# A Ln and Exp division with a Newton step in both layers' WKV, and the first layer's WKV one unit further ahead

## The chip, the cores and the metric

The program runs on one core of a Trainium2 chip. The metric is the device time of one execution in microseconds (us). TensorE (PE), VectorE (DVE), ScalarE (ACT), GpSimd (POOL) and the DMA queues each work through their own list of instructions in order and meet only at semaphores.

## What is computed

Two layers work on x of 4 x 512 tokens x 512 channels. Both begin with a bidirectional WKV in float32, whose key and value are the same tensor k:

```
ek = exp(min(k, 30));  ekv = ek * k;  euk = exp(min(u + k, 30))
num = scan(ekv) + reversed_scan(ekv) - ekv + euk * k
den = scan(ek)  + reversed_scan(ek)  - ek  + euk
out = sigmoid(x) * num / max(den, 1e-8) * (0.8 + 0.2 * tf)
```

Here `tf` is one number per batch entry and a scan is `a = a * decay + in` over the 512 tokens. The first layer sends its result through a shared SwiGLU feed-forward and through the best 2 of 16 SwiGLU experts. The second layer sends its own through a feed-forward with ternary weights (silu, gelu, layer norm). Each layer adds its result to x.

## The kernel before

The kernel has three long stages, each with one written list of work for every engine.

**Shared stage (lines 274 to 690).** A unit u is one batch entry b and one block c of 128 channels, `u = 4 * b + c`; there are 16. The engines run over b from 0 to 4 and c from 0 to 3. In step u the shared feed-forward of batch entry b-1 runs beside the WKV of later units: two of its six hidden tiles at each c from 0 to 2, and at c = 3 the four down products. The lists in step u, before the change:

- DVE: `prep_dve(u+2)` clips k twice (L214, L215). `mix_dve(u+1)` does the four scans (L244, L247), joins them (L251), adds the u terms (L255), multiplies the clipped denominator by `1 + exp(-x)` (L259), takes the reciprocal (L262) and writes `mixed` (L266), one of two buffers. Then `hidden` makes two tiles (L518, L522), which wait for ACT's tanh.
- ACT: `x_hi(u)` copies `mixed` (L448) and its transpose (L452). `prep_act(u+2)` does Exp of both clipped keys (L221, L223) and then, when x has landed, Exp(-x) and +1 (L225, L227). At b = 1 come two `sum_abs` over raw weights (L478), at b = 0 the copies of up to four shared weight pieces (L496). Then the tanh of two tiles (L460), their copies (L467), two more `sum_abs` at b = 1, and at c = 3 the four evictions of the down products (L473).
- POOL: `x_lo(u)` (L386), `prep_pool(u+2)` (L232, L234), at b = 0 the low parts of the same pieces (L428), and the low parts of the hidden tiles (L392).
- SP issues every load from one queue. `load(u)` brings x of unit u and k of unit u+1; it waits until unit u-2 has been mixed. The 14 pieces go through 4 staging buffers, so piece n waits for the low part of piece n-4. `load(n // 4 + 2)` stands behind pieces 3, 7 and 11. The loads of a batch entry stand ahead of the stores of the shared output.

**Expert stage (lines 696 to 1110).** 47 blocks of 128 rows go through gathered experts; the second layer's WKV is spread over them, one unit over three blocks (parts 0, 1 and 2). In a block ACT does `a_hi` (L866), splits new up weights (L887), does the tanh (L917), `b_hi`, the eviction, and splits new down weights (L895). At part 2 it first waits for a rounded weight piece (L1008), and closes with the ternary copy (L931) and the Exps of the next unit. DVE does `a_lo` (L953), the `early` part of the WKV, `hidden` (L962, L967), `b_lo` (L957) and the `late` part. Its reciprocal (L1031) is the late part 2, its product (L987) the early part 0. POOL makes the low parts of the weights (L844, L848) and works through one expert's up weights, then its down weights.

**Final stage.** It does the second layer's feed-forward over 16 row tiles, and the change leaves it alone.

## Time and profile before

| what | value |
|---|---|
| three runs | 1116.66, 1119.1, 1121.54 us; median 1119.1 |
| the profiled execution | 1120.05 us, of which 1118.3 us are the span |
| mean granted clock of TensorE | 0.893 |
| busy in the span | PE 799.5, DVE 917.1, ACT 525.4, POOL 452.7 us |

The span is what the engines' records cover; the remaining 1.75 us of the execution lie around it. The shares of busy time are averages over three stages with different limits, so they have to be read stage by stage.

### The profile page before, as it was taken

How to read it: one execution, taken by the hardware profiler on the slowest of the kernel's cores; microseconds unless marked ns; L12 is line 12 of the kernel's file. 1: busy time of each engine (PE TensorE's matmuls, PEld its weight loads, DVE VectorE, ACT ScalarE, POOL GpSimd, SP SyncE). 2: the span in 40 equal slices, each digit the busy share in tenths (PEclk: the TensorE clock that was granted, in tenths of full speed). 3: DMA queues.
4: the chain of work that ended last, by engine and by line, in shares of the span. 5: the costliest groups of instructions: out<-in, count | busy, mean ns of one | idle time of the engine just before them, and what ended most of it. 6: DMA issues, size and time to landing. Idle time of an engine off the chain costs nothing. (4 is left out here: it accounts for less than half of the span.)

```text
span 1118.3 us, 15391 instructions
## 1 busy us (share of the span) xinstructions
PE 799.5 (71%) x3948; PEld 610.0 (55%) x3949; DVE 917.1 (82%) x971; ACT 525.4 (47%) x858; POOL 452.7 (40%) x352
## 2 busy tenths in 40 slices
PE   1018859778999589949849769889834667678765
PEld 1017637557676477849749658778722333333332
DVE  6999994986831189989989979999926999999885
ACT  3335533323211344543534525454314888888884
POOL 3863313413257442453271554464044444552210
PEclk9999879889999899978969869999956799998998
DMA  3327662320034835544553555564157344431111
GB/s 119 99 78 240 231 216 76 132 85 1 20 123 170 281 118 173 192 130 165 185 157 134 176 169 166 169 211 157 39 191 185 74 97 103 104 91 42 38 38 38
DMA packets 66217, 145.81 MB, mean 130 GB/s; under 512 B 7731, under 2 KB 7731, under 8 KB 65907
## 3 DMA queue, kind: packets, MB, share of 16 engines
q1 hardware_dynamic: 56438, 120.02, 32.2%
q0 software_dynamic: 9728, 25.17, 8.8%
q8 instruction: 24, 0.39, 0.1%
q14 instruction: 27, 0.22, 0.1%
HBM read 103.75 MB, written 41.42 MB: 130 GB/s over the span
## 5 line engine op out<-in xcount | busy, mean ns | idle before, releaser
L1081 PE MATMUL ps<-wuh,ah 128*128 x376 | 138.1, 367 | 68.6 <-POOL wul L844 65.0
L844 POOL TENSOR_TENSOR wul<-rawu,wuh 128x704 f32 (+1 forms) x64 | 117.1, 1859 | 124.0 <-ACT wuh L887 124.0
L1081 PE MATMUL ps<-wul,ah 128*128 x376 | 131.2, 349 | 0.0
L1081 PE MATMUL ps<-wuh,al 128*128 x376 | 131.0, 348 | 0.0
L1081 PEld LDWEIGHTS ps<-wuh,ah 128*128 128x128 f32 x376 | 79.5, 211 | 78.8 <-issue 78.6
L848 POOL TENSOR_TENSOR wdl<-rawd,wdh 128x512 f32 (+3 forms) x48 | 68.5, 1454 | 95.1 <-ACT wdh L895 95.1
L1411 PE MATMUL ps_i<-wq,xqT 128*128 128x512 bf16 x256 | 76.1, 464 | 35.8 <-DVE pre L1358 34.7
L917 ACT ACTIVATE gatev<-ps 128x352 f32<-128x352 f32 x47 | 21.6, 460 | 130.5 <-DVE piece L1008 59.3
L1081 PEld LDWEIGHTS ps<-wul,ah 128*128 128x128 f32 x376 | 79.6, 212 | 0.1
L648 PE MATMUL ps_u<-xh,s13h 128*128 128x512 f32 (+1 forms) x192 | 79.6, 415 | 0.0
L1081 PEld LDWEIGHTS ps<-wuh,al 128*128 128x128 f32 x376 | 79.4, 211 | 0.0
L648 PE MATMUL ps_u<-xl,s13h 128*128 128x512 f32 (+1 forms) x192 | 78.1, 407 | 0.0
L648 PE MATMUL ps_u<-xh,s13l 128*128 128x512 f32 (+1 forms) x192 | 77.9, 406 | 0.0
L628 PE MATMUL ps_t<-ident,mixed 128*128 128x128 f32 x64 | 13.5, 347 | 85.9 <-DVE mixed L266 85.9
L392 POOL TENSOR_TENSOR hl<-hf,hh 128x512 fp32r<-128x512 f32 (+1 forms) x24 | 32.7, 1366 | 96.5 <-ACT hh L467 96.4
L887 ACT ACTIVATE wuh<-rawu 128x704 f32 (+1 forms) x64 | 48.4, 787 | 49.2 <-DMA rawu<-w 48.2
L1411 PEld LDWEIGHTS ps_i<-wq,xqT 128*128 128x128 bf16 x256 | 28.3, 115 | 78.7 <-issue 61.4
L1454 PE MATMUL ps_z<-wq,hqT 128*128 128x512 bf16 x256 | 61.4, 395 | 13.5 <-ACT hqT L1248 13.5
L1094 PE MATMUL ps_o<-wdh,bh 128*128 x141 | 60.9, 432 | 4.8 <-DVE bl L957 4.7
L518 DVE SCALAR_TENSOR_TENSOR th<-th,ps_u 128x512 f32<-128x512 f32 (+1 forms) x24 | 16.4, 683 | 57.5 <-ACT th L460 57.5
L661 PE MATMUL ps_y<-s2h,hh 128*128 128x512 f32 x96 | 43.9, 457 | 27.1 <-ACT y_sb L473 26.5
L1222 POOL TENSOR_TENSOR rstd<-msv,half 128x1 f32<-128x1 f32 x16 | 13.9, 870 | 111.1 <-ACT msv L1273 111.1
(214 smaller groups left out, 2400.6 us busy)
## 6 DMA issues: line engine op xcount, KB each, us to landing
rawu<-w SPq DMA_DIRECT2D x64, 352.0 KB, 4.1
rows_in<-xslots SPq DMA_DIRECT2D x47, 256.0 KB, 3.5
yslots<-y_sb SPq DMA_DIRECT2D x47, 256.0 KB, 2.4
xslots<-zero SPq DMA_DIRECT2D x9, 1280.0 KB, 6.9
k_in<-kT SPq DMA_DIRECT2D x32, 256.0 KB, 3.0
raw<-wp SPq DMA_DIRECT2D x16, 512.0 KB, 4.7
rawd<-w SPq DMA_DIRECT2D x32, 256.0 KB, 4.4
piece<-wp SPq DMA_DIRECT2D x16, 512.0 KB, 5.2
```

The costliest lines, as they stand in the source:

```text
L392: pool.tensor_tensor(hl[0:r, f], hf[0:r, f % 2], f32(hh[0:r, f]), ALU.subtract).then_inc(s["h_lo"], 1)
L518: dve.scalar_tensor_tensor(out=th[0:r, f % 2], in0=th[0:r, f % 2], scalar=1.0, in1=ps_u[0:r, f % 2, 0], op0=ALU.add, op1=ALU.mult).then_in ...
L648: last = pe.matmul(ps_u[0:r, f % 2, w], l_, r_[:, b % 2, c], start=(c == 0 and i == 0), stop=(c == CK - 1 and i == 2))
L661: last = pe.matmul(ps_y[:], l_, r_, start=(f == 0 and i == 0), stop=(f == SFT - 1 and i == 2))
L844: pool.tensor_tensor(buffer(wul, n, j), rawu[:, j], f32(buffer(wuh, n, j)), ALU.subtract).then_inc(s["pool_lo"], 1)
L848: pool.tensor_tensor(buffer(wdl, n, j)[0:r], rawd[0:r, j], f32(buffer(wdh, n, j)[0:r]), ALU.subtract).then_inc(s["pool_lo"], 1)
L887: act.activation(buffer(wuh, n, j), rawu[:, j], ACT.Copy).then_inc(s["wu_hi"], 1)
L917: act.activation(gatev[:], ps_1[:, p, 0:F], ACT.Tanh, scale=0.5).then_inc(s["tanh"], 1)
L1081: last = pe.matmul(ps[:, p, 0:F], l_[:, p, c], r_, start=(c == 0 and k == 0), stop=(c == CK - 1 and k == 2))
L1094: last = pe.matmul(ps_o[:], l_[0:r, p, f], r_, start=(f == 0 and k == 0), stop=(f == FT - 1 and k == 2))
L1411: pe.matmul(ps_i[:, n * C:(n + 1) * C], xqT[:, t % 2, c], w1q[:, 2 * c + n // 2, (n % 2) * C:(n % 2 + 1) * C], start=c == 0, stop=False)
L1454: last = pe.matmul(ps_z[:], hqT[:, k], w2q[:, k // 2, (k % 2) * C:(k % 2 + 1) * C], start=k == 0, stop=k == IK - 1)
```

## The change

The reciprocal on DVE leaves both layers. ACT computes `y = exp(-ln(den))`, and DVE applies one Newton step folded with the output factor: `(den * y - 2) * (num * y * factor)`, with a negated factor. In the first layer the sigmoid becomes `0.5 * (1 + tanh(x / 2))`. DVE's step u is now `scan(u+2)`, `divide(u+1)`, `prep(u+3)`, `sum(u+2)`, and then the hidden tiles as before. Cut to its core:

```diff
...
-                dve.tensor_scalar(ev[:, p, 1], k_in[:, p], 30.0, None, ALU.min).then_inc(s["k_clipped"], 1)
+                wait(dve, s["mixed_ready"], u - 1)
+                dve.tensor_scalar(ev[:, p, 1], k_in[:, p], 30.0, None, ALU.min).then_inc(s["clipped"], 1)
                 dve.tensor_scalar(uv[:, p, 1], k_in[:, p], wu_sb[:, 1, u % CK:u % CK + 1], 30.0,
-                                  ALU.add, ALU.min).then_inc(s["uk_clipped"], 1)
+                                  ALU.add, ALU.min).then_inc(s["clipped"], 1)
...
             def prep_act(act, u):
                 p = u % 2
-                act.wait_ge(s["k_clipped"], u + 1)
+                act.wait_ge(s[f"x_in{p}"], landed(u))
+                act.activation(x_in[:, p], x_in[:, p], ACT.Tanh, scale=0.5).then_inc(s["gate"], 1)
+                act.wait_ge(s["clipped"], 2 * u + 1)
                 act.activation(ev[:, p, 1], ev[:, p, 1], ACT.Exp).then_inc(s["ek_ready"], 1)
-                act.wait_ge(s["uk_clipped"], u + 1)
+                act.wait_ge(s["clipped"], 2 * u + 2)
                 act.activation(uv[:, p, 1], uv[:, p, 1], ACT.Exp).then_inc(s["eu_ready"], 1)
-                act.wait_ge(s[f"x_in{p}"], landed(u))
-                act.activation(x_in[:, p], x_in[:, p], ACT.Exp, scale=-1.0).then_inc(s["ex"], 1)
-                act.wait_ge(s["ex"], 2 * u + 1)
-                act.activation(x_in[:, p], x_in[:, p], ACT.Copy, bias=1.0).then_inc(s["ex"], 1)
+            def invert_act(act, u):
+                p = u % 2
+                act.wait_ge(s["step"], 3 * u + 3)
+                act.activation(ev[:, p, 1], fw[:, p, 1], ACT.Ln).then_inc(s["inv"], 1)
+                act.wait_ge(s["inv"], 2 * u + 1)
+                act.activation(ev[:, p, 1], ev[:, p, 1], ACT.Exp, scale=-1.0).then_inc(s["inv"], 1)
...
-            def mix_dve(dve, u):
-                b, c, p = u // CK, u % CK, u % 2
-                d = decay[:, 0, b, c:c + 1]
+            def scan_dve(dve, u):
+                p = u % 2
                 held = ps_d[:, u:u + 1].to_broadcast([P, T])
-                steps = 8
                 dve.wait_ge(s["ev_ready"], u + 1)
-                wait(dve, s["mixed_ready"], u)
+                wait(dve, s["mixed_ready"], u - 1)
+                wait(dve, s["step"], 3 * u - 2)
...
+                                           ALU.mult, ALU.add).then_inc(s["scan"], 1)
+            def sum_dve(dve, u):
+                b, c, p = u // CK, u % CK, u % 2
+                dve.wait_ge(s["scan"], 4 * u + 4)
+                dve.scalar_tensor_tensor(out=fw[:, p, :, 0:T - 1], in0=bw[:, :, 1:T], scalar=decay[:, 0, b, c:c + 1],
+                                         in1=fw[:, p, :, 0:T - 1], op0=ALU.mult, op1=ALU.add).then_inc(s["step"], 1)
                 dve.wait_ge(s["uv_ready"], u + 1)
...
-                dve.scalar_tensor_tensor(out=fw[:, 1], in0=fw[:, 1], scalar=1e-8, in1=x_in[:, p],
-                                         op0=ALU.max, op1=ALU.mult).then_inc(s["step"], 1)
-                dve.wait_ge(s["step"], steps * u + 7)
-                dve.reciprocal(fw[:, 1], fw[:, 1]).then_inc(s["step"], 1)
...
+                dve.wait_ge(s["step"], 3 * u + 1)
+                dve.tensor_tensor(fw[:, p], fw[:, p], uv[:, p], ALU.add).then_inc(s["step"], 1)
+                dve.wait_ge(s["step"], 3 * u + 2)
+                dve.tensor_scalar(fw[:, p, 1], fw[:, p, 1], 1e-8, None, ALU.max).then_inc(s["step"], 1)
+            def divide_dve(dve, u):
+                b, p = u // CK, u % 2
+                dve.wait_ge(s["inv"], 2 * u + 2)
+                dve.tensor_tensor(uv[:, p, 1], fw[:, p, 1], ev[:, p, 1], ALU.mult).then_inc(s["newton"], 1)
+                dve.scalar_tensor_tensor(out=fw[:, p, 0], in0=fw[:, p, 0], scalar=half_out[:, b:b + 1], in1=ev[:, p, 1],
+                                         op0=ALU.mult, op1=ALU.mult).then_inc(s["newton"], 1)
+                dve.wait_ge(s["newton"], 3 * u + 2)
+                dve.scalar_tensor_tensor(out=fw[:, p, 0], in0=uv[:, p, 1], scalar=-2.0, in1=fw[:, p, 0],
+                                         op0=ALU.add, op1=ALU.mult).then_inc(s["newton"], 1)
+                dve.wait_ge(s["gate"], u + 1)
                 wait(dve, s["mixed_read"], u - 1)
                 wait(dve, s["x_lo"], u - 1)
...
-            return load, load_k, prep_dve, prep_act, prep_pool, mix_dve
+                dve.wait_ge(s["newton"], 3 * u + 3)
+                dve.scalar_tensor_tensor(out=mixed[:, p], in0=x_in[:, p], scalar=1.0, in1=fw[:, p, 0],
+                                         op0=ALU.add, op1=ALU.mult).then_inc(s["mixed_ready"], 1)
...
                 load(sp, 1)
+                load(sp, 2)
...
                     sp.dma_start(stage[0:rows, n % 4, 0:cols], src).then_inc(s[f"piece_in{n % 4}"], 16)
                     if n in (3, 7, 11):
-                        load(sp, n // 4 + 2)
+                        load(sp, n // 4 + 3)
...
                 for b in range(1, B + 1):
-                    for u in range(5 if b == 1 else CK * b + 3, min(CK * (b + 1) + 3, NUNIT)):
-                        if u in (7, 8, 9, 10):
-                            raw_loads(4 * (u - 7) + 2)
+                    for u in range(6 if b == 1 else CK * b + 4, min(CK * (b + 1) + 4, NUNIT)):
+                        if u in (8, 9, 10, 11):
+                            raw_loads(4 * (u - 8) + 2)
                         load(sp, u)
...
+                for u in range(3):
+                    prep_pool(pool, u)
...
-                        if CK * b + c + 2 < NUNIT:
-                            prep_pool(pool, CK * b + c + 2)
+                        if CK * b + c + 3 < NUNIT:
+                            prep_pool(pool, CK * b + c + 3)
...
                 prep_act(act, 0)
                 prep_act(act, 1)
+                invert_act(act, 0)
+                prep_act(act, 2)
+                invert_act(act, 1)
...
+                        if CK * b + c + 3 < NUNIT:
+                            prep_act(act, CK * b + c + 3)
                         if CK * b + c + 2 < NUNIT:
-                            prep_act(act, CK * b + c + 2)
+                            invert_act(act, CK * b + c + 2)
...
-                mix_dve(dve, 0)
+                scan_dve(dve, 0)
+                sum_dve(dve, 0)
+                scan_dve(dve, 1)
+                divide_dve(dve, 0)
+                prep_dve(dve, 2)
+                sum_dve(dve, 1)
                 for b in range(B + 1):
                     for c in range(CK):
...
-                            prep_dve(dve, u + 2)
+                            scan_dve(dve, u + 2)
                         if u + 1 < NUNIT:
-                            mix_dve(dve, u + 1)
+                            divide_dve(dve, u + 1)
+                        if u + 3 < NUNIT:
+                            prep_dve(dve, u + 3)
+                        if u + 2 < NUNIT:
+                            sum_dve(dve, u + 2)
...
                     if part == 0 and (type(u) is not int or 1 <= u < NUNIT - 1):
                         k_load(u + 1, (p + 1) % 2, False)
-                        piece_load(u + 1, (p + 1) % 2, False)
+                    if part == 1 and (type(u) is not int or 1 <= u < NUNIT - 1):
+                        piece_load(u + 1, p, False)
...
-                    if part == PER - 1:
-                        act.wait_ge(s["rounded"], u + 1)
+                    if part == 0 and not is_first(u):
+                        invert(u - 1)
...
+                    if part == 0 and not is_first(u):
+                        ternary(u - 1, 1 - p)
                     if part == PER - 1:
-                        ternary(u, part_parity(p, part))
...
+                def invert(u):
+                    act.wait_ge(s["step"], 9 * u + 7)
+                    act.activation(bw[:, 0], fw[:, 1], ACT.Ln).then_inc(s["inv"], 1)
+                    act.wait_ge(s["inv"], 2 * u + 1)
+                    act.activation(bw[:, 0], bw[:, 0], ACT.Exp, scale=-1.0).then_inc(s["inv"], 1)
                 def ternary(m, p):
+                    act.wait_ge(s["rounded"], m + 1)
...
                 def finish(u):
-                    dve.wait_ge(s["step"], STEPS * u + 8)
-                    dve.scalar_tensor_tensor(out=ratio[:, ds(u)].rearrange("p a t -> p (a t)"), in0=fw[:, 0],
-                                             scalar=out1[:, ds(u)], in1=fw[:, 1],
-                                             op0=ALU.mult, op1=ALU.mult).then_inc(s["ratio"], 1)
+                    dve.wait_ge(s["inv"], 2 * u + 2)
+                    dve.tensor_tensor(bw[:, 1], fw[:, 1], bw[:, 0], ALU.mult).then_inc(s["step"], 1)
+                    dve.scalar_tensor_tensor(out=fw[:, 0], in0=fw[:, 0], scalar=out1[:, ds(u)], in1=bw[:, 0],
+                                             op0=ALU.mult, op1=ALU.mult).then_inc(s["step"], 1)
+                    dve.wait_ge(s["step"], STEPS * u + 9)
+                    dve.scalar_tensor_tensor(out=ratio[:, ds(u)].rearrange("p a t -> p (a t)"), in0=bw[:, 1],
+                                             scalar=-2.0, in1=fw[:, 0],
+                                             op0=ALU.add, op1=ALU.mult).then_inc(s["ratio"], 1)
...
                 def early(u, p, part):
                     if part == 0:
-                        if not is_first(u):
-                            finish(u - 1)
                         dve.wait_ge(s["exped"], 2 * u + 1)
                         dve.tensor_tensor(ev[:, 0], ev[:, 1], k_in[:, p], ALU.mult).then_inc(s["ev_ready"], 1)
                     if part == 1:
-                        dve.wait_ge(s["step"], STEPS * u + 4)
-                        dve.scalar_tensor_tensor(out=fw[:, :, 0:T - 1], in0=bw[:, :, 1:T], scalar=decay1[:, ds(u)],
-                                                 in1=fw[:, :, 0:T - 1], op0=ALU.mult, op1=ALU.add).then_inc(s["step"], 1)
-                        dve.wait_ge(s[f"w_in{p}"], 8 * (u - p) + 16)
-                        dve.tensor_scalar(piece[p][:], piece[p][:], winv1[:, ds(u)], -1.0, ALU.mult, ALU.max).then_inc(s["scaled"], 1)
+                        for j in range(2):
+                            scan(u, bw, j, True)
                     if part == 2:
-                        dve.wait_ge(s["scaled"], u + 1)
-                        dve.tensor_scalar(piece[p][:], piece[p][:], 1.0, ROUND, ALU.min, ALU.add).then_inc(s["rounded"], 1)
-                        if type(u) is not int or u < NUNIT - 1:
-                            clip(u + 1, 1 - p)
-                def late(u, p, part):
-                    if part == 0:
-                        if not is_first(u):
-                            dve.wait_ge(s["ratio"], u)
-                        dve.wait_ge(s["ev_ready"], u + 1)
-                        for to, back in ((fw, False), (bw, True)):
-                            for j in range(2):
-                                scan(u, to, j, back)
-                    if part == 1:
-                        dve.wait_ge(s["exped"], 2 * u + 2)
-                        dve.tensor_tensor(uv[:, 0], uv[:, 1], k_in[:, p], ALU.mult).then_inc(s["uv_ready"], 1)
                         dve.wait_ge(s["uv_ready"], u + 1)
                         dve.wait_ge(s["step"], STEPS * u + 5)
                         dve.tensor_tensor(fw[:], fw[:], uv[:], ALU.add).then_inc(s["step"], 1)
                         dve.wait_ge(s["step"], STEPS * u + 6)
                         dve.tensor_scalar(fw[:, 1], fw[:, 1], 1e-8, None, ALU.max).then_inc(s["step"], 1)
+                        if type(u) is not int or u < NUNIT - 1:
+                            clip(u + 1, 1 - p)
+                def late(u, p, part):
+                    if part == 0:
+                        if not is_first(u):
+                            finish(u - 1)
+                            dve.wait_ge(s["ratio"], u)
+                        dve.wait_ge(s["ev_ready"], u + 1)
+                        for j in range(2):
+                            scan(u, fw, j, False)
+                    if part == 1:
+                        dve.wait_ge(s["step"], STEPS * u + 4)
+                        dve.scalar_tensor_tensor(out=fw[:, :, 0:T - 1], in0=bw[:, :, 1:T], scalar=decay1[:, ds(u)],
+                                                 in1=fw[:, :, 0:T - 1], op0=ALU.mult, op1=ALU.add).then_inc(s["step"], 1)
+                        dve.wait_ge(s["exped"], 2 * u + 2)
+                        dve.tensor_tensor(uv[:, 0], uv[:, 1], k_in[:, p], ALU.mult).then_inc(s["uv_ready"], 1)
                     if part == 2:
-                        dve.wait_ge(s["step"], STEPS * u + 7)
-                        dve.reciprocal(fw[:, 1], fw[:, 1]).then_inc(s["step"], 1)
+                        dve.wait_ge(s[f"w_in{p}"], 8 * (u - p) + 16)
+                        dve.tensor_scalar(piece[p][:], piece[p][:], winv1[:, ds(u)], -1.0, ALU.mult, ALU.max).then_inc(s["scaled"], 1)
+                        dve.wait_ge(s["scaled"], u + 1)
+                        dve.tensor_scalar(piece[p][:], piece[p][:], 1.0, ROUND, ALU.min, ALU.add).then_inc(s["rounded"], 1)
...
```

## Rows read from the trace of the kernel before

**Rows 1.** Busy time by stretch: us, then each engine, granted clock, DMA share, GB/s

```profile
24.32:87.00 62.68, 10.52 (x48) 10.12 (x48) 61.70 (x47) 22.23 (x39) 43.60 (x26) 1.00 0.33 102
87.00:138.25 51.25, 46.10 (x197) 37.07 (x198) 48.79 (x47) 27.26 (x49) 18.34 (x14) 0.90 0.68 238
138.25:178.32 40.07, 26.34 (x108) 19.55 (x108) 27.11 (x24) 16.57 (x30) 9.92 (x8) 0.83 0.51 176
185.09:218.15 33.06, 28.39 (x123) 21.93 (x122) 32.44 (x32) 11.43 (x20) 12.91 (x11) 0.90 0.19 70
218.15:255.90 37.75, 28.45 (x108) 21.11 (x108) 29.57 (x24) 10.01 (x18) 9.93 (x8) 0.86 0.27 100
...
372.83:823.32 450.49, 357.48 (x1881) 319.72 (x1881) 402.85 (x432) 195.11 (x348) 185.25 (x112) 0.89 0.49 160
```

**Rows 2.** Timeline of DVE, one unit's WKV: start, us, line, what

```profile
153.74 2.33 DVE L244 TENSOR_TENSOR_SCAN fw<-ps_d,ev 128x512 f32<-128x512 f32 x2
155.98 2.31 DVE L247 TENSOR_TENSOR_SCAN bw<-ps_d,ev 128x512 f32<-128x512 f32 x2
158.33 1.28 DVE L251 SCALAR_TENSOR_TENSOR fw<-bw,decay,fw 128x1022 f32<-128x1022 f32 x1
159.72 1.23 DVE L255 TENSOR_TENSOR fw<-fw,uv 128x1024 f32<-128x1024 f32 x1
160.98 0.69 DVE L259 SCALAR_TENSOR_TENSOR fw<-fw,x_in 128x512 f32<-128x512 f32 x1
161.70 3.35 DVE L262 RECIPROCAL fw<-fw 128x512 f32<-128x512 f32 x1
165.09 0.75 DVE L266 SCALAR_TENSOR_TENSOR mixed<-fw,unit_out 128x512 f32<-128x512 f32 x1
```

**Rows 3.** Timeline of ACT at a change of function, near 866 us

```profile
864.46 1.97 ACT L1259 ACTIVATE hid<-ps_i,halfalpha 128x2048 f32<-128x2048 f32 x1
866.45 1.28 ACT L1267 ACT_TABLE_LOAD   x1
```

**Rows 4.** Timeline of POOL and of SP's queue in the first units

```profile
29.33 8.97 POOL L428 TENSOR_TENSOR s13l<-stage,s13h 128x704 fp32r<-128x704 f32 x4
...
31.04 7.61 SPq L349 DMA_DIRECT2D stage<-sw  x4
40.97 0.33 SPq L199 DMA_DIRECT2D x_in<-xT  x1
```

**Rows 5.** The tile x_in: from issue to landing, all 16 loads

```profile
DMA to landing us min/median/max: 2.4/2.7/4.3
```

**Rows 6.** Timeline of ACT, then DVE, in the step from 104.0 to 121.0 us

```profile
104.66 1.04 ACT L478 ACTIVATE junk<-raw 128x1024 bf16<-128x1024 f32 x1
...
112.86 0.58 ACT L460 ACTIVATE th<-ps_u 128x512 f32<-128x512 f32 x1
...
118.33 0.68 DVE L518 SCALAR_TENSOR_TENSOR th<-th,ps_u 128x512 f32<-128x512 f32 x1
```

**Rows 7.** Timeline of ACT where the down products are evicted

```profile
151.08 1.06 ACT L478 ACTIVATE junk<-raw 128x1024 bf16<-128x1024 f32 x1 [3.32 <-DMA raw<-wp]
...
153.40 0.58 ACT L473 ACTIVATE y_sb<-ps_y 128x512 f32<-128x512 f32 x1
...
248.30 0.60 ACT L473 ACTIVATE y_sb<-ps_y 128x512 f32<-128x512 f32 x1 [6.76 <-PE ps_y L661]
```

**Rows 8.** Timeline of DVE, ACT and POOL in the expert stage

```profile
428.36 0.43 DVE L1028 TENSOR_SCALAR fw<-fw 128x512 f32<-128x512 f32 x1
...
430.02 0.46 ACT L917 ACTIVATE gatev<-ps 128x352 f32<-128x352 f32 x1 [4.71 <-DVE piece L1008]
...
432.09 3.34 DVE L1031 RECIPROCAL fw<-fw 128x512 f32<-128x512 f32 x1
432.22 0.62 ACT L858 ACTIVATE ev<-ev 128x512 f32<-128x512 f32 x1
...
637.07 3.71 POOL L848 TENSOR_TENSOR wdl<-rawd,wdh 128x512 f32 x3 [7.44 <-ACT wdh L895]
```

More of the change, by code:

```diff
@@ L93, in build @@
         unit_u = keep("unit_u", [P, B, CK], F32)
+        half_out = weight[:, 0, 0:B]
         wscale = keep("wscale", [P, 2], F32)
@@ L176, in _ @@
                 dve.tensor_scalar(dfac[:], tf[:], 0.5, 0.5, ALU.mult, ALU.add).then_inc(s["tf"], 1)
-                dve.tensor_scalar(ofac[:], tf[:], 0.2, 0.8, ALU.mult, ALU.add).then_inc(s["tf"], 1)
+                dve.tensor_scalar(ofac[:], tf[:], -0.2, -0.8, ALU.mult, ALU.add).then_inc(s["tf"], 1)
+                dve.tensor_scalar(half_out, tf[:], -0.1, -0.4, ALU.mult, ALU.add).then_inc(s["tf"], 1)
                 dve.wait_ge(s["tf"], 3)
@@ L243, in mix_dve @@
                 for j in range(2):
-                    dve.tensor_tensor_scan(fw[:, j], held, ev[:, p, j], 0.0,
-                                           ALU.mult, ALU.add).then_inc(s["step"], 1)
+                    dve.tensor_tensor_scan(fw[:, p, j], held, ev[:, p, j], 0.0,
+                                           ALU.mult, ALU.add).then_inc(s["scan"], 1)
                 for j in range(2):
                     dve.tensor_tensor_scan(bw[:, j, ::-1], held, ev[:, p, j, ::-1], 0.0,
-                                           ALU.mult, ALU.add).then_inc(s["step"], 1)
@@ L249, in mix_dve @@
-                dve.wait_ge(s["step"], steps * u + 4)
-                dve.scalar_tensor_tensor(out=fw[:, :, 0:T - 1], in0=bw[:, :, 1:T], scalar=d, in1=fw[:, :, 0:T - 1],
-                                         op0=ALU.mult, op1=ALU.add).then_inc(s["step"], 1)
-                dve.wait_ge(s["uv_ready"], u + 1)
-                dve.wait_ge(s["step"], steps * u + 5)
-                dve.tensor_tensor(fw[:], fw[:], uv[:, p], ALU.add).then_inc(s["step"], 1)
-                dve.wait_ge(s["step"], steps * u + 6)
@@ L258, in mix_dve @@
-                dve.wait_ge(s["ex"], 2 * u + 2)
-                dve.scalar_tensor_tensor(out=fw[:, 1], in0=fw[:, 1], scalar=1e-8, in1=x_in[:, p],
-                                         op0=ALU.max, op1=ALU.mult).then_inc(s["step"], 1)
-                dve.wait_ge(s["step"], steps * u + 7)
-                dve.reciprocal(fw[:, 1], fw[:, 1]).then_inc(s["step"], 1)
-                dve.wait_ge(s["step"], steps * u + 8)
+                                           ALU.mult, ALU.add).then_inc(s["scan"], 1)
@@ L264, in mix_dve @@
                 wait(dve, s["mixed_read"], u - 1)
                 wait(dve, s["x_lo"], u - 1)
-                dve.scalar_tensor_tensor(out=mixed[:, p], in0=fw[:, 0], scalar=unit_out[:, b, c:c + 1], in1=fw[:, 1],
-                                         op0=ALU.mult, op1=ALU.mult).then_inc(s["mixed_ready"], 1)
-            return load, load_k, prep_dve, prep_act, prep_pool, mix_dve
+                dve.wait_ge(s["newton"], 3 * u + 3)
+                dve.scalar_tensor_tensor(out=mixed[:, p], in0=x_in[:, p], scalar=1.0, in1=fw[:, p, 0],
+                                         op0=ALU.add, op1=ALU.mult).then_inc(s["mixed_ready"], 1)
@@ L274, in build @@
+            return load, load_k, prep_dve, prep_act, invert_act, prep_pool, scan_dve, sum_dve, divide_dve
         tok = at("tok", [P, NT, C], F32, D)
@@ L280, in build @@
                 ("uv", [P, 2, 2, T], F32),
-                ("fw", [P, 2, T], F32),
+                ("fw", [P, 2, 2, T], F32),
                 ("bw", [P, 2, T], F32),
@@ L284, in build @@
             ps_d = st.enter_context(nc.psum_tensor("ps_d", [P, B * CK], F32))
-            load, load_k, prep_dve, prep_act, prep_pool, mix_dve = wkv(s, bufs, ps_d)
+            load, load_k, prep_dve, prep_act, invert_act, prep_pool, scan_dve, sum_dve, divide_dve = wkv(s, bufs, ps_d)
             mixed = bufs[-1]
@@ L944, in _ @@
                 evict(NBLK - 2, (NBLK - 2) % 2)
-                act.wait_ge(s["rounded"], NW)
+                invert(NUNIT - 1)
                 ternary(NW - 1, (NW - 1) % 2)
@@ L968, in hidden @@
                                              op0=ALU.mult, op1=ALU.mult).then_inc(s["hidden"], 1)
-                STEPS = 8
+                STEPS = 9
                 def clip(u, p):
@@ L998, in early @@
                     if part == 1:
[L999 to L1008 removed]
+                        for j in range(2):
+                            scan(u, bw, j, True)
+                    if part == 2:
+                        dve.wait_ge(s["uv_ready"], u + 1)
+                        dve.wait_ge(s["step"], STEPS * u + 5)
+                        dve.tensor_tensor(fw[:], fw[:], uv[:], ALU.add).then_inc(s["step"], 1)
+                        dve.wait_ge(s["step"], STEPS * u + 6)
+                        dve.tensor_scalar(fw[:, 1], fw[:, 1], 1e-8, None, ALU.max).then_inc(s["step"], 1)
                         if type(u) is not int or u < NUNIT - 1:
```

19 lines of the change are left out of this document (5 added, 14 removed).

## The prediction

> **What bounds the kernel now.** I read the windows first, one for each stretch of a stage, then the timelines inside the stretches that DVE fills, then the few ACT, POOL and queue rows that a changed step passes through. While batch entry 0 is prepared, DVE is busy 61.70 of 62.68 us and PE 10.52: four steps of 15.7 us, bound by DVE. The three steps with hidden tiles at b = 1 take 51.25 us, 17.1 each, DVE 95% busy; two such steps at b = 2 take 33.06. In the stretches with the down products DVE has slack: 40.07 us with 27.11 busy, and 37.75 with 29.57. The 47 expert blocks take 450.49 us, 9.6 each, with DVE busy 402.85 [rows 1]. So DVE is the first limit in most of both stages that the change touches, and the rest of it is waiting that more DVE speed would not buy.
>
> **What it takes off DVE.** In the first layer a unit gives up the product with 1 + exp(-x), the reciprocal and the last product: 0.69 + 3.35 + 0.75 = 4.79 us [rows 2]. It gains four products of 128x512 with two tile operands at 0.69 to 0.75 each (the nearest rows are those of the same size), 2.85, and a one-source maximum, which in the expert stage takes 0.43 [rows 2, 8]: 3.3. So 1.5 us a unit come off. Scans (4.64), join and sum (1.28 + 1.23) stay. Over the 14 units that are not in the prologue this is 21 us if DVE alone counts. In the second layer 3.34 + 0.7 become three products, 2.0 [rows 2, 8]: 1.9 us a unit, 15 units, at most 29; I keep 15 of it as the most that can be had, since DVE already waits for 47.6 us of the stage [rows 1].
>
> **What it puts on ACT.** Exp, Tanh, Copy and the rest follow one another on ACT without a gap until the final stage, where the change of function shows ACT_TABLE_LOAD, 1.28 us, 0.02 us after the tanh ended [rows 3]. Ln is in no row. If it shares the table with Exp and Tanh, an inversion costs two activations of 0.62 [rows 8], 1.24; if not, a load goes ahead of Ln and another ahead of Exp: 1.24 + 2 x 1.28 = 3.8. I take the second, by the row that it is nearest to: a function that ACT has not run since the last load brings a load there. The bounds of a switch are 0 and 1.28; 32 inversions make 64 loads.
>
> By the Trainium skill, "ScalarE: Activation LUTs", "Table sets: the hidden batching unit", tanh and ln are in different sets, and calls should be grouped by set. By this rule the two loads are there; interleaved as here, nothing is grouped.
>
> **Where this ACT time lies.** In ACT's step the inversion of unit u+2 stands behind `prep_act(u+3)` and ahead of everything that feeds this step's hidden tiles. And `prep_act` now begins with x, which landed last before: the load of x(u+3) is issued when unit u+1 has been mixed. That is at 4.6 + 2.85 = 7.45 us into DVE's new step; the x load lands 2.4 to 4.3 us after its issue, median 2.7 [rows 5]. The old order ran both Exps without x. Then tanh and two Exps (1.7) and the inversion (3.8) follow, and only then the tiles' tanh, for which DVE waits.
>
> *b = 0.* No hidden tiles, but a loop over the weight pieces: ACT copies a piece, POOL takes four low parts in 8.97 us, SP then issues piece 7 or 11, and behind it the x load [rows 4]. Now x is needed first: 8.97 + 0.45 + 2.7 + 1.7 + 3.8 + 0.8 (the first copy; an estimate) = 18.4 us a turn against 15.7. The prologue holds unit 1's scans and sum as well, 7.7 us with its prep: the first loop step starts at 32 to 33 instead of 24.3. The steps then are 12.7 (a unit less to do), 18.4, 18.4 and 17.1, and end at 99.3 instead of 87.0: **+12.3**.
>
> *b = 1, c = 0 to 2.* 7.45 + 2.8 (x) + 1.7 + 3.8 + 2.5 (two sums over raw weights of 1.04 + 0.19 us) + 0.6 (tanh) + 2.7 (four DVE products) = 21.5 us a step, where DVE's own work was 17.1 [rows 5, 6]. The first has to wait for the 14th piece, 23.7. 66.7 - 51.25 = **+15.5**. Before, the tanh at 112.86 stood ready 5.5 us ahead of the DVE instruction at 118.33 that uses it [rows 6]: this is all the cover there was, and the chain is 10 us longer.
>
> *c = 3.* The evictions of the down products stand behind the inversion and four sums. Before, they began at 153.40, 15.15 us into the step, after 3.32 us of waiting for raw weights [rows 7]. The raw loads move with the x loads, a unit later. Now: 15.75 (end of the inversion) + 2.5 + 4.3 (a raw load, by the slowest landing of rows 5) + 2.3 = 24.9: **+9.8**. PE waits for these buffers, so it lands on the path.
>
> *b = 2, 3.* Without the sums a step with hidden tiles is 19.0; two of them 38.0 against 33.06: **+4.9**. The evictions near 225 and 248 (that one waited 6.76 for PE [rows 7]) lose **3**, the rest 0.4; the last stretch has no WKV left. Sum of the shared stage: **+46**.
>
> **Expert stage.** At part 0 the inversion stands between the exps and a_hi of one block and the tanh of the next. From DVE's clip to its next hidden products ACT needs 1.2 (exps) + 0.6 + 3.8 + 0.46 = 6 us, of which the first 0.5 lies under the clip; DVE has 3.9 of its own in that time (two products, b_lo, the piece's 0.75 + 0.68, a_lo, a product). So the 1.9 saved are all but spent: I keep 0.4 a unit, **-6**. The bound on the other side is that ACT's wait for the rounded piece (4.71 us at the row of 430.02) goes [rows 8]; it was idle time of an engine that is not the bound. At blocks that a new expert's weights bound, POOL's low parts of the down weights wait for ACT's split, 7.44 us at 637.07 [rows 8]. An inversion ahead of that split is 3.8 us there; three such blocks fall on part 0: **+11**. The moved piece load and ternary copy I cost at nothing: one unit's slack of 28 us hides them, and without it they cost 1.05 and a landing. Stage: **+4** (bounds -15 and +20).
>
> **The sum.** The profiled execution took 1120.05 us (1118.3 span), 0.95 above the median of the three, 1119.1. 1120 + 46 + 4 = 1170, less 0.95: **1169 us**. Half a per cent, 5.6 us, is about what a measurement of this kernel can tell from no change.
>
> **Rivals.** *Ln costs no load* (0.10). For it: Exp, Tanh and Copy already run without one; against: rows 3. Some 11 inversions on the shared stage's path lose 2.56 each, and the evictions' chain 1: -29 there, -8 in the expert stage: 1132.
>
> *DVE is the bound and nothing else* (0.11). The inversion would end before DVE reaches the tiles, because the unit further ahead gives the chain a whole step. For it: DVE's 95% to 98% in rows 1, and the inversion's input is ready a step before its use. Against: the inversion needs no slack for its own result, but it holds the tanh behind it. It decides if ACT ends prep and inversion earlier than about 12 us into a step, that is if x lands before the unit is mixed, which the load's wait excludes. Then -21 and -15: 1119 - 36 = 1083, faster.
>
> *Each switch costs more than its load* (0.09). Nothing in rows 3 speaks for it, as the load begins 0.02 us after the tanh. If a switch cost its load twice over, 2.56 us (a doubling that I assume, because ACT may have to empty first), the 11 shared inversions and some of the expert ones would add 30: 1199. The Trainium skill, "ScalarE: Activation LUTs", "What ACT_TABLE_LOAD costs", has 1283 ns for a load, and this case's trace agrees with its 1.28; it also has a drain of about 1380 ns, 2.66 in all, of which no row here shows anything.
>
> *The two cancel* (0.03): losses at b = 0 and 1 half of what I made them and the expert stage at its -15, within 0.5%. The other 0.67 are the forecast, between 1145 and 1190 by the landing times (1.6 us more in eleven steps) and the expert bounds.
>
> **How the numbers follow.** Faster by over 0.5%: 0.11, and 0.01 out of the first rival; within: 0.03; slower: 0.85. The range from 1125 to 1198 leaves out the DVE rival, nearly all of the drain's and the forecast's tails: 0.2.
>
> **What would show it.** ACT_TABLE_LOAD 66 times instead of 2, 1.28 us each. Steps of about 18.4 us at b = 0, with ACT idle for x ahead of its first tanh. At b = 1, DVE idle 4 to 5 us ahead of its hidden products, released by ACT. The first down eviction some 25 us into its step. The expert stage starting 46 us later and 450 to 460 long. Wrong would be: two loads only; DVE above 95% busy in the first two stretches with steps below 15 us; or the expert stage under 440.

## The result and the profile after

The changed kernel takes 1196.6 us (median of 4 runs), the kernel before 1120.3 in the same comparison: ratio 1.0674, interval [1.0626, 1.0722]. It is 76 us slower, where the forecast had 50 more. The spans of the two profiled executions differ by 74 us. The windows of the profiled execution (span 1192.6 us), one for each stretch that [rows 1] show; columns as there:

```profile
33.20:98.61 65.41, 10.96 (x50) 10.13 (x49) 59.90 (x53) 33.97 (x50) 39.08 (x25) 1.00 0.27 87
98.61:170.27 71.66, 48.95 (x200) 38.79 (x200) 43.45 (x53) 40.17 (x63) 20.98 (x17) 0.88 0.55 181
170.27:219.10 48.83, 26.00 (x100) 18.89 (x101) 22.14 (x29) 23.10 (x36) 9.63 (x8) 0.72 0.42 143
225.87:263.50 37.63, 29.47 (x130) 22.68 (x128) 26.87 (x36) 17.47 (x26) 12.39 (x11) 0.86 0.26 98
263.50:303.99 40.49, 25.29 (x100) 18.49 (x101) 21.85 (x28) 16.31 (x24) 9.61 (x8) 0.79 0.26 91
420.26:895.81 475.55, 359.38 (x1880) 320.40 (x1880) 344.28 (x447) 254.95 (x412) 187.32 (x112) 0.88 0.47 151
```

The pairs are 98.61 for 87.00 (the end of b = 0), 71.66 for 51.25, 48.83 for 40.07, 37.63 for 33.06, 40.49 for 37.75 and 475.55 for 450.49 or, to DVE's last product of the WKV, 447.89. DVE's busy time in the expert stage fell from 402.85 to 344.28 us and the stage still grew: the lines of the division went from 79.0 to 41.4 us, and two unchanged operations on the weight piece, now at another place in the list, from 44.5 to 24.9. So DVE's speed was not what the stage lacked. The expert stage begins at 420.3 instead of 372.8 (+47.4); it is 27.7 longer; the final stage is the same. In no stretch but the first is DVE still busy nine tenths of the time: it waits for ACT. The groups of instructions that show it, idle time ahead of each at the end of its row:

```profile
L542 DVE SCALAR_TENSOR_TENSOR th<-th,ps_u 128x512 f32<-128x512 f32 (+1 forms) x24 | 16.4, 684 | 122.6 <-ACT th L479 122.6
L1001 DVE SCALAR_TENSOR_TENSOR gatev<-gatev,ps 128x352 f32<-128x352 f32 x47 | 24.0, 511 | 92.4 <-ACT gatev L951 92.4
L224 ACT ACTIVATE x_in<-x_in 128x512 f32<-128x512 f32 x16 | 10.1, 631 | 101.3 <-DMA x_in<-xT 101.3
```

Before, the waits of DVE for the two tanhs were 57.5 and 21.4 us (total, times, longest), and ACT waited 1.1 us for x in the whole program:

```profile
DVE th L518 <- ACT th L460: 57.5, 12, 12.5
DVE gatev L962 <- ACT gatev L917: 21.4, 8, 5.6
```

ACT's step at b = 1, in order of time; it holds everything that the forecast listed, in that order:

```profile
137.38 0.63 ACT L224 ACTIVATE x_in<-x_in 128x512 f32<-128x512 f32 x1 [6.41 <-DMA x_in<-xT]
...
139.07 1.28 ACT L234 ACT_TABLE_LOAD   x1
140.37 0.63 ACT L234 ACTIVATE ev<-fw 128x512 f32<-128x512 f32 x1
141.02 1.28 ACT L236 ACT_TABLE_LOAD   x1
142.31 0.63 ACT L236 ACTIVATE ev<-ev 128x512 f32<-128x512 f32 x1
142.85 1.04 ACT L497 ACTIVATE junk<-raw 128x1024 bf16<-128x1024 f32 x1
...
145.12 1.06 ACT L479 ACTIVATE th<-ps_u 128x512 f32<-128x512 f32 x2
```

The program has 66 loads of a table, each 1.28 us: two that the kernel before had too, and for each of the 32 inversions one ahead of Ln and one ahead of the Exp behind it. A load starts within 0.02 us of the activation ahead of it, and where its operand is there the next activation starts 0.02 us behind it. No drain of ACT shows beyond the load: the 2.66 us of the Trainium skill ("ScalarE: Activation LUTs", "What ACT_TABLE_LOAD costs") are not in this trace, its 1283 ns are. The trace agrees with the rule of the Trainium skill on table sets ("ScalarE: Activation LUTs", "Table sets: the hidden batching unit") in the number, two loads for each inversion between tanhs; by its line that ln followed by exp takes one load there would be none between Ln and Exp, and this trace has one there (141.02).

### The profile page after: what moved, and what is told of

It is laid out like the page before. It is cut to its first block and busy times, and to the rows that moved or that the text cites. A ratio compares the mean times of both kernels' runs of the same rounds, so it can differ in the third digit from the quotient of the medians.

```text
span 1192.6 us, 15561 instructions
## 1 busy us (share of the span) xinstructions
PE 800.7 (67%) x3931; PEld 610.7 (51%) x3949; DVE 830.5 (70%) x1020; ACT 635.5 (53%) x970; POOL 451.1 (38%) x352
## 5 line engine op out<-in xcount | busy, mean ns | idle before, releaser
L878 POOL TENSOR_TENSOR wul<-rawu,wuh 128x704 f32 (+1 forms) x64 | 114.2, 1812 | 129.7 <-ACT wuh L921 129.6
L882 POOL TENSOR_TENSOR wdl<-rawd,wdh 128x512 f32 (+3 forms) x48 | 73.4, 1554 | 108.1 <-ACT wdh L929 108.1
L542 DVE SCALAR_TENSOR_TENSOR th<-th,ps_u 128x512 f32<-128x512 f32 (+1 forms) x24 | 16.4, 684 | 122.6 <-ACT th L479 122.6
L1001 DVE SCALAR_TENSOR_TENSOR gatev<-gatev,ps 128x352 f32<-128x352 f32 x47 | 24.0, 511 | 92.4 <-ACT gatev L951 92.4
L1495 PE MATMUL ps_z<-wq,hqT 128*128 128x512 bf16 x241 | 58.2, 395 | 15.9 <-ACT hqT L1289 15.7
L661 PE MATMUL ps_t<-ident,mixed 128*128 128x128 f32 x64 | 12.3, 324 | 78.7 <-DVE mixed L284 49.8
L951 ACT ACTIVATE gatev<-ps 128x352 f32<-128x352 f32 x47 | 21.5, 456 | 81.3 <-PE ps L1122 81.3
L224 ACT ACTIVATE x_in<-x_in 128x512 f32<-128x512 f32 x16 | 10.1, 631 | 101.3 <-DMA x_in<-xT 101.3
```

What stands on the lines that cost most here:

```text
L878: pool.tensor_tensor(buffer(wul, n, j), rawu[:, j], f32(buffer(wuh, n, j)), ALU.subtract).then_inc(s["pool_lo"], 1)
L882: pool.tensor_tensor(buffer(wdl, n, j)[0:r], rawd[0:r, j], f32(buffer(wdh, n, j)[0:r]), ALU.subtract).then_inc(s["pool_lo"], 1)
L1001: dve.scalar_tensor_tensor(out=gatev[:], in0=gatev[:], scalar=1.0, in1=ps_1[:, p, 0:F], op0=ALU.add, op1=ALU.mult).then_inc(s["silu"], 1)
L1495: last = pe.matmul(ps_z[:], hqT[:, k], w2q[:, k // 2, (k % 2) * C:(k % 2 + 1) * C], start=k == 0, stop=k == IK - 1)
```

## The experiments

Starts of the expert stage (one profiled execution each; the kernel before has 372.8, the changed one 420.3) carry the first layer's part; totals are ratios to the kernel before. The spacing of DVE's scans (one pair of forward scans for each unit) gives the length of a step.

**noload_first** prices the loads of the first layer. It leaves the logarithm out, and with it the value of the layer.

```diff
-                act.activation(ev[:, p, 1], fw[:, p, 1], ACT.Ln).then_inc(s["inv"], 1)
+                act.activation(ev[:, p, 1], fw[:, p, 1], ACT.Copy, scale=0.001).then_inc(s["inv"], 1)
```

> In the first layer's inversion the Ln becomes a Copy with scale 0.001, so ACT runs as many instructions on as many elements but needs no load of a table there; what the layer computes is no longer the reference's, so only the time up to the start of the expert stage is read. Theory A (the two loads stand in front of the hidden tiles' tanh in every step): 11 steps with the inversion on the path lose 2 x 1.28 us each, the prologue and the evictions a little more: the expert stage starts about 30 us earlier than in the changed kernel, at about 390 us instead of 420.3. Rival B (the order of the work is the cost: x lands late, and the tiles wait for it): the loads hide behind that, the start moves by less than 10 us, to above 410. Rival C (the prologue that runs one unit further ahead and the piece loop): steps at b = 1 stay at 21.4 us.

The start came at 398.8: 21 us earlier, not 30, and 26 of the 47 us stayed. DVE still waited 9.4, 6.3 and 6.7 us ahead of the tiles at b = 1 (12.3, 7.2 and 7.3 with the loads). The whole of this kernel takes longer than the changed one, ratio 1.1063 [1.1019, 1.1106]: its expert stage took 538.9 us with the other values, so its total says nothing about the loads.

**noload_second** does the same in the second layer (`bw[:, 0]` from `fw[:, 1]`, one line); it leaves that logarithm out.

> The same in the second layer alone: Ln becomes a Copy with scale 0.001 in the expert stage; the routing and all the work stay. Theory A: DVE waits 2.95 us for the tanh at each part 0 of an undisturbed unit, and this goes with the loads; 15 units by about 2.3 us: the expert stage is 33 us shorter than the 475 of the changed kernel, about 442, a little below the 448 of before; total about 1163. Rival D (the new products of DVE share SBUF with POOL's low parts, 5.1 instead of 3.7 us at line 882): the stage keeps more than half of its 28 us, above 462. Rival E (ACT has a gap of 1.4 us ahead of a_hi that was not counted): it stays, so the stage ends between, at 450 to 455.

The expert stage took 449.0 us instead of 475.5, ratio 1.0473 [1.0434, 1.0511] instead of 1.0674. Nearly the whole loss of this stage is the loads. Rival D falls, as the stage is far below 462. The 442 of theory A was not reached either: the stage ended 1 us below the 450 to 455 of rival E, ACT's gap of 1.4 us. The wait ahead of line 1001 went from 92.4 to 58.2 us; it was 21.4 in the kernel before, where DVE was busy 46 us more in this stage.

**first_only** and **second_only** join one stage's new lists to the other's old ones.

> The first layer as in the changed kernel, the second as before (one sign moves with it). If the losses of the stages are separate: +47.4 us of the shared stage alone, 1167 to 1168, ratio 1.042, and an expert stage of 448. If the expert stage's loss came from what the first stage leaves behind (loads under way, clock), it would keep part of its 28 us and be above 455.

Measured 1.0444 [1.0395, 1.0493], start 419.0, expert stage 445.4.

> The second layer as in the changed kernel, the first as before (one sign moves with it). Separate losses: +28 us, 1147 to 1149, ratio 1.025, expert stage about 475, its start at 372.8. If the forecast's term for the expert stage (+4) had been right and something of the shared stage had come on top, the ratio would be 1.004.

Measured 1.0260 [1.0206, 1.0314], start 372.6, expert stage 478.2. The losses add up: 47.9 and 29.4 us of time over the kernel before, where both together lose 76.3.

**x_behind** moves x's tanh in the changed kernel from `prep_act` to behind the inversion.

```diff
...
-                act.wait_ge(s[f"x_in{p}"], landed(u))
-                act.activation(x_in[:, p], x_in[:, p], ACT.Tanh, scale=0.5).then_inc(s["gate"], 1)
...
                         if CK * b + c + 2 < NUNIT:
                             invert_act(act, CK * b + c + 2)
+                        if CK * b + c + 3 < NUNIT:
+                            gate_act(act, CK * b + c + 3)
...
```

> Changed kernel with one thing moved: x's tanh stands behind the inversion instead of ahead of the Exps, so neither Exps nor inversion wait for x. Rival B (the late x is the cost of the order): the DVE waits ahead of the tiles' product (7.2 us at b = 1, 4.9 at b = 2) shrink by 3 us or more, and the expert stage starts 20 us earlier. Theory A2 (the inversion's own input is the last thing DVE makes before it turns to the tiles, so it can't be early whatever x does): these waits shrink by 0.5 to 1 us only; the steps of the piece loop at b = 0, where x lands last, lose 2 to 3 us each: start of the expert stage 10 to 14 us earlier, total about 1185.

It gained nothing: ratio 1.0709 [1.0670, 1.0748], start 421.6. Both readings failed: B with its 20 us, A2 with its 10 to 14, for the turns at b = 0 grew from 18.2 to 18.9 us instead of losing 2 to 3. The waits ahead of the tiles did shrink by 1.3 (7.2 to 5.9, 4.9 to 3.6), but DVE's own work grew. With the Exps earlier, POOL's products run beside DVE's sum, here the timeline of DVE and then ACT's inversion:

```profile
135.47 2.10 DVE L269 TENSOR_TENSOR fw<-fw,uv 128x1024 f32<-128x1024 f32 x1
137.61 1.37 DVE L271 TENSOR_SCALAR fw<-fw 128x512 f32<-128x512 f32 x1
...
139.02 0.63 ACT L237 ACTIVATE ev<-fw 128x512 f32<-128x512 f32 x1 [2.75 <-DVE fw L271]
```

In the changed kernel the same two take 1.23 and 0.43. ACT stands at the inversion for 2.75 us until the maximum is there: its input is the last thing that DVE makes before it turns to the tiles, so an inversion ahead of their tanh is on the path here wherever x stands.

**inv_behind** moves that: `invert_act(u + 2)` stands behind the loop over the tiles' tanh.

```diff
-                        if CK * b + c + 2 < NUNIT:
-                            invert_act(act, CK * b + c + 2)
...
                         for f in tiles_of(b, c):
                             tanh(b - 1, f)
+                        if CK * b + c + 2 < NUNIT:
+                            invert_act(act, CK * b + c + 2)
```

> Changed kernel with the other thing moved: the inversion stands behind the tanh of this step's tiles (behind the piece copies at b = 0), x's tanh stays ahead of the Exps; all 66 loads stay. Theory A2: the whole inversion of 3.8 us leaves the path of every step with tiles; the 7.2 us of wait at b = 1 become about 3.5, the 4.9 at b = 2 about 1 or none; with the piece loop (-3.8 x 3) the expert stage starts 25 to 35 us earlier, total about 1165, more than the loads' own 21 us. Rival B: the tiles still wait for x, the waits shrink by less than 2 us, total above 1185.

Start 403.8, 16.5 us earlier (ratio 1.0535 [1.0497, 1.0574]), with all loads in place: less than the 25 to 35 expected, and less than the 21 that the loads alone gave. At b = 2 the waits went from 4.9 to 1.0 us, as A2 has it. At b = 1 they stayed at 6.9 and 5.9 where 3.5 was expected, and ACT's timeline shows who came forward:

```profile
126.97 0.64 ACT L224 ACTIVATE x_in<-x_in 128x512 f32<-128x512 f32 x1 [5.10 <-DMA x_in<-xT]
...
132.31 1.06 ACT L497 ACTIVATE junk<-raw 128x1024 bf16<-128x1024 f32 x1 [3.67 <-DMA raw<-wp]
```

**tiles_first** does both. It also puts the first two raw sums of a step ahead of the Exps and, at c = 3, two evictions ahead of the inversion.

> Changed kernel with both moved in the first layer: ACT does the raw sums, the Exps, the piece copies and the tiles' tanh first, then the inversion, the copies and x's tanh; at the c = 3 steps two evictions go ahead of the inversion. All 66 loads stay. If order alone made the shared stage's loss, DVE's waits ahead of the tiles vanish where PE isn't the bound and its 1.5 us a unit come through: expert stage from about 365 us, 7 below before and 55 below the changed kernel; total about 1142 with the second layer's +28. If the loads cost something wherever they stand, the start stays above 372.8.

Start 410.6, ratio 1.0587 [1.0540, 1.0634]: far from 365. DVE waited 8.1 and 7.2 us ahead of the tiles at b = 1, now for raw sums, and a new stall came at c = 3, an eviction for a store that stands in SP's list behind the load of x for unit 11:

```profile
126.99 1.06 ACT L500 ACTIVATE junk<-raw 128x1024 bf16<-128x1024 f32 x1 [9.97 <-DMA raw<-wp]
...
195.77 0.60 ACT L495 ACTIVATE y_sb<-ps_y 128x512 f32<-128x512 f32 x1 [7.79 <-DMA yshared<-y_sb]
```

**tiles_first_only** has the same first layer and the old second one.

> The same first layer, with the second layer as before. Expected 1112, ratio 0.994, by the start at 365 and an expert stage of 448. If the run ahead or the loads cost something that the order doesn't hide, 1119 or more.

Ratio 1.0345 [1.0305, 1.0385], start 415.5, where 0.994 and 365 were expected. The two profiles of one first layer differ by 5 us, so starts are not read more finely than that between separate programs.

**queue_tiles_only** gives SP's list its old places again. That needs x out of `prep_act`'s front: with x first, ACT would wait for x of unit 7 ahead of the sums for which the raw pair ahead of that load waits.

```diff
-                    for u in range(6 if b == 1 else CK * b + 4, min(CK * (b + 1) + 4, NUNIT)):
-                        if u in (8, 9, 10, 11):
-                            raw_loads(4 * (u - 8) + 2)
+                    for u in range(6 if b == 1 else CK * b + 3, min(CK * (b + 1) + 3, NUNIT)):
+                        if u in (7, 8, 9, 10):
+                            raw_loads(4 * (u - 7) + 2)
...
-                        if u in (8, 9, 10):
-                            raw_loads(4 * (u - 7))
+                        if u in (7, 8, 9):
+                            raw_loads(4 * (u - 6))
```

> As tiles_first_only, and SP's list keeps the old places of the raw loads and of the stores: the raw pair of a step stands ahead of x of the same step, and a batch entry's stores of y ahead of the load of its last unit but one. Theory Q (with the tiles first, what is left at b = 1 is the queue: the raw sums wait 9 to 10 us for loads behind x, and the third eviction waits 7.8 us for a store behind an x load): waits of 8.1 and 7.2 us ahead of the tiles at b = 1 go below 2, the stall of the evictions goes: expert stage from about 383 us, 30 earlier than in tiles_first_only; total about 1130. Rival: the raw sums themselves (2.5 us) and the landings are the limit, start above 400.

Start 375.3, 40 us earlier; 1121.5 us, ratio 1.0011 [0.9990, 1.0032]. The waits at b = 1 are 3.2, 1.0 and 1.2 us. All 32 loads of the first layer are still in it.

**queue_recip** takes the inversion off ACT and puts a reciprocal of unit u+1 into DVE's list.

```diff
...
-                dve.tensor_tensor(uv[:, p, 1], fw[:, p, 1], ev[:, p, 1], ALU.mult).then_inc(s["newton"], 1)
+                dve.reciprocal(ev[:, p, 1], fw[:, p, 1]).then_inc(s["newton"], 1)
...
-                dve.scalar_tensor_tensor(out=fw[:, p, 0], in0=uv[:, p, 1], scalar=-2.0, in1=fw[:, p, 0],
-                                         op0=ALU.add, op1=ALU.mult).then_inc(s["newton"], 1)
...
-                        if u + 2 < NUNIT:
-                            invert_act(act, u + 2)
...
```

> The same lists with the inversion taken out of ACT: DVE makes the reciprocal of unit u+1 ahead of its products (3.35 us, two products instead of four); no load of a table is left in the first layer. If Ln on ACT, well placed, is worth anything, this is slower than queue_tiles_only by DVE's 1.5 us a step, some 15 us. If the gain on DVE is lost to POOL (four two-operand products take 5.4 us at b = 0 where they take 2.8 at b = 2, the reciprocal 3.35 everywhere), the two are within 5 us; total 1120 to 1130.

Start 378.7, 1124.2 us, ratio 1.0028 [1.0007, 1.0049]: 2.7 us above queue_tiles_only, with intervals that overlap. The two are within 5 us, as the second reading has it, and its reason holds for b = 0. DVE's groups from 40 to 88 us (b = 0), first with the Newton step, then with the reciprocal:

```profile
L278 DVE SCALAR_TENSOR_TENSOR fw<-fw,weight,ev 128x512 f32<-128x512 f32 x3 | 6.0, 2014 | 0.0
...
L281 DVE SCALAR_TENSOR_TENSOR fw<-uv,fw 128x512 f32<-128x512 f32 x3 | 4.0, 1320 | 0.1
L277 DVE TENSOR_TENSOR uv<-fw,ev 128x512 f32<-128x512 f32 x3 | 2.8, 946 | 0.0
```

```profile
L277 DVE RECIPROCAL ev<-fw 128x512 f32<-128x512 f32 x4 | 13.3, 3319 | 0.0
...
L279 DVE SCALAR_TENSOR_TENSOR fw<-fw,weight,ev 128x512 f32<-128x512 f32 x3 | 2.3, 752 | 0.1
```

But the gain on DVE was not lost to POOL alone. DVE's first scans at c = 3 and behind it, first with the Newton step, then with the reciprocal:

```profile
143.61 2.32 DVE L255 TENSOR_TENSOR_SCAN fw<-ps_d,ev 128x512 f32<-128x512 f32 x2
...
192.32 2.33 DVE L255 TENSOR_TENSOR_SCAN fw<-ps_d,ev 128x512 f32<-128x512 f32 x2
```

```profile
149.37 2.32 DVE L255 TENSOR_TENSOR_SCAN fw<-ps_d,ev 128x512 f32<-128x512 f32 x2
...
192.60 2.33 DVE L255 TENSOR_TENSOR_SCAN fw<-ps_d,ev 128x512 f32<-128x512 f32 x2
```

At the end of b = 1 the Newton kernel stood 5.8 us ahead, and the down products took back 5.5 of it. There the inversion stands between the evictions.

**ahead_recip** makes the same exchange in the changed kernel's own order and queue.

> The changed kernel's first layer in its own order and queue, with the inversion taken out of ACT and a reciprocal on DVE instead; second layer as before. It leaves the run ahead by one unit and x ahead of the Exps. Against first_only (start of the expert stage 419.0) it takes the whole inversion off: theory A: 3.8 us off ACT and 1.9 on DVE in a wait; start at about 392, total 1139. Where it stays above 372.8, that rest is the price of the run ahead itself, with no Ln in it.

Start 412.4, ratio 1.0314 [1.0274, 1.0355]; 392 was expected. With no inversion on ACT and no load of a table in the first layer, 40 of the 47 us are still there by the starts (36 of 48 by the medians). Against queue_recip, which does the same operations in the other order and with the other queue, it starts 34 us later. ACT's timeline at b = 1:

```profile
129.81 0.63 ACT L224 ACTIVATE x_in<-x_in 128x512 f32<-128x512 f32 x1 [7.98 <-DMA x_in<-xT]
...
135.44 1.06 ACT L495 ACTIVATE junk<-raw 128x1024 bf16<-128x1024 f32 x1 [3.96 <-DMA raw<-wp]
```

**queue_noload** is queue_tiles_only without the logarithm of the first layer.

> queue_tiles_only with the first layer's Ln made a Copy with scale 0.001 (no loads of a table; the layer's result is another, and only the start of the expert stage is read). Behind the tiles' tanh the inversion has slack: the start moves by less than 5 us against queue_tiles_only. If the loads cost their time wherever they stand, it moves by 15 to 20 us.

Start 360.4, 15 us earlier: the expectation of under 5 failed. (Its total, ratio 1.0263 [1.0226, 1.0300], holds an expert stage of 493.2 us with the other values and says nothing about the loads.) In queue_tiles_only the last three evictions of the first c = 3 came at 163.90, 171.09 and 177.95, the inversion behind the first of them; here they are 5.3 us apart. ACT first in queue_tiles_only, then in this run:

```profile
163.90 0.60 ACT L495 ACTIVATE y_sb<-ps_y 128x512 f32<-128x512 f32 x1 [7.10 <-PE ps_y L707]
164.51 1.28 ACT L237 ACT_TABLE_LOAD   x1
...
171.09 0.58 ACT L495 ACTIVATE y_sb<-ps_y 128x512 f32<-128x512 f32 x1
```

```profile
158.07 0.60 ACT L495 ACTIVATE y_sb<-ps_y 128x512 f32<-128x512 f32 x1 [6.21 <-PE ps_y L707]
...
163.39 0.60 ACT L495 ACTIVATE y_sb<-ps_y 128x512 f32<-128x512 f32 x1 [0.73 <-PE ps_y L707]
```

The whole stretch of that c = 3 is 5.7 us shorter. At b = 2 the first step took 17.8 us there and 15.7 here, without a wait of DVE in either: two products that ran beside POOL's low parts took 1.75 and 1.78 us there and 0.66 and 0.74 here. So the loads were not free there either; this kernel's other values are the one reservation.

## Why the forecast was right, and where it was not

The direction and the mechanism were right: slower, 66 loads of 1.28 us, ACT ahead of DVE's tiles. The size was not: 76 us for 50. The time lies above the 1145 to 1190 of the forecast itself, and inside the range up to 1198 by little. By its steps:

- **b = 0** was forecast to end at 99.3 and ended at 98.6. **b = 1**: steps of 21.5, measured 21.4 and 21.9; the first was 28.3 for 23.7. Its x took 7.8 us to land, issued behind two raw loads and a store of zeros; that these held it up was not tested. So b = 1 lost 20.4 for 15.5. **c = 3**: first eviction forecast 24.9 us into the step; it came 24.1 into it (8.8 lost for 9.8). The stretches at **b = 2** lost 4.6 and 2.7 for 4.9 and 3. **Shared stage**: +46 forecast, +47.4 measured, so near because b = 1 was 4.9 short and the other terms together 3.4 too high.
- **The expert stage** is the term that was mis-sized: +4 forecast, +27.7 measured, above the bound of +20. The timeline of an undisturbed unit:

```profile
845.29 0.62 ACT L894 ACTIVATE uv<-uv 128x512 f32<-128x512 f32 x1
847.31 0.60 ACT L900 ACTIVATE ah<-ps_x 128x512 fp32r<-128x512 f32 x1 [1.40 <-issue]
...
852.18 0.52 DVE L1001 SCALAR_TENSOR_TENSOR gatev<-gatev,ps 128x352 f32<-128x352 f32 x1 [2.95 <-ACT gatev L951]
```

  The sum went from the clip to the next hidden products and left out the 1.4 us that ACT stands between the Exps and a_hi, so that DVE waits 2.95 us and not the 1.6 that it gives (6 less 0.5 less 3.9). From block 42 to block 45 this unit took 22.2 us, 20.6 before: 1.6 lost where 0.4 was to be gained. Over 15 units that would be 24 us, and block 12 alone, which waits for weights, adds 4.5 (an estimate; 27.7 were measured). The loads are the other part of that chain: in noload_second 26.5 of the 27.7 are gone with them. The idea that the 1.9 us were "all but spent" had the sign of the balance wrong. The term is also added up wrongly, since -6 and +11 make +5, and its bounds with the landing times (+16 and +17.6) would have put the upper end of the forecast at 1203 and not at 1190.
- **"1.5 us a unit come off DVE"** holds only away from POOL. At b = 2 the four products take 2.8 us; at b = 0, beside POOL's low parts, 5.4, and the reciprocal 3.35 in both. In the changed kernel join and sum moved out of POOL's way instead (from 24 to 100 us 1.27 and 1.23, in the same window before 2.00 and 2.09). Two turns at b = 0 took 18.2 and 18.1 us for 18.4, but DVE was busy 16.6 and 16.4 us of them and not the 14.2 of the forecast; the slowed products ended just as the last low part did, and x went out then:

```profile
56.38 1.93 DVE L284 SCALAR_TENSOR_TENSOR mixed<-x_in,fw 128x512 f32<-128x512 f32 x1
```

```profile
58.34 0.33 SPq L201 DMA_DIRECT2D x_in<-xT  x1
```

  So that term came out right in part by luck: the low parts took 7.9 us for 8.97, x 3.1 for 2.7, and DVE had its last product done 12.2 us into the step for 7.45. The groups of the changed kernel from 24 to 100 us:

```profile
L275 DVE SCALAR_TENSOR_TENSOR fw<-fw,weight,ev 128x512 f32<-128x512 f32 x5 | 7.5, 1508 | 0.0
L278 DVE SCALAR_TENSOR_TENSOR fw<-uv,fw 128x512 f32<-128x512 f32 x5 | 7.1, 1418 | 0.2
L284 DVE SCALAR_TENSOR_TENSOR mixed<-x_in,fw 128x512 f32<-128x512 f32 x5 | 6.8, 1354 | 0.6
...
L274 DVE TENSOR_TENSOR uv<-fw,ev 128x512 f32<-128x512 f32 x5 | 5.4, 1075 | 0.0
```

- **The chain at b = 1 was one of two.** The forecast put the whole 10 us on x, inversion and loads, and the later raw loads only at c = 3. Right behind that chain stood another of nearly its length: x, then the raw pair behind it in SP's list, then the sums, then the tanh. So parts of the loss do not add up: no loads gave 21 us, the inversion behind the tiles 16, x behind it none; order and queue together 44 (419.0 to 375.3), of which the queue alone made 40 once the tiles stood first (38 by the medians). A reciprocal on DVE in place of the whole inversion gave 7 (12 by the medians), but away from POOL it also has 4.8 us a unit on DVE where the Newton step has 2.8, so it is no clean price of the inversion.
- **The rivals.** "No loads" was priced at 29 less in the first layer and 8 in the second; taken out, they gave 21 and 26.5. "DVE is the bound and nothing else" fell on the ground that was given, the tanh behind the inversion. The costlier switch fell with the 0.02 us behind each load. The signs: DVE's wait at b = 1 was to be 4 to 5 us and was 7.2, the expert stage 450 to 460 long and was 475.5.

What stays open: how the 40 us that ahead_recip keeps divide between x ahead of the Exps and the raw loads, since neither was tried alone there; and whether the second layer's inversion has a place that costs nothing. No version beat the kernel before.

## What to carry to other kernels

When a step is moved ahead, write down for each engine's list what the new first wait releases, and then the second-latest chain too: removing the latest one buys only the distance to the next. Price an operation taken off the busiest engine with the rows of the stretch in which its replacement will run, since a one-source reciprocal and four two-source products react differently to a neighbour. Count a function in another table set as two loads in every place where it stands between two of the first set, and look at what is queued behind it, not at who needs its result.

## What the runs showed of the hardware

A load of a table took 1.283 us at every one of its places, also right behind an activation, with 0.02 us on each side where the next operand was there. A one-source maximum of 128x512 took 1.37 us beside POOL's products and 0.43 away from them, so a single source does not by itself protect an operation; the reciprocal did not move (3.32 to 3.35 us at every place). POOL's three low parts of a down weight took 5.1 us with DVE's two-source products beside them (529.69) and 3.7 beside scans (614.31); in the kernel before the two values were 5.3 and 3.7.
